# Placing the expert choice and the query rotation elsewhere in VectorE's order

## What was changed

VectorE's expert choice (`choose`) goes from slot 2, ahead of that slot's maxima, to slot 1, behind that slot's maxima. The query products (`rotary_products("q", ...)`) go from ahead of slot 2's maxima to behind them. GpSimd's sum of the two products goes from slot 2 to slot 3 and its lower part from slot 3 to slot 4; ScalarE's upper part goes from slot 3 to slot 4. TensorE makes the gate logits ahead of the transposes of the normalised rows. The amount of work is the same.

```diff
-TURNS = {0: (("out_t", -2), ("max_t", 0)), 1: (("wo", -2), ("un_t", 3), ("gate", -3)),
+TURNS = {0: (("out_t", -2), ("max_t", 0)), 1: (("wo", -2), ("gate", -3), ("un_t", 3)),
...
                     if s == 2 and ok(i + 3):
                         latent_factors(i + 3)
+                    if s == 3 and ok(i + 3):
                         rotate(i + 3, 0)
-                    if s == 3 and ok(i + 3):
+                    if s == 4 and ok(i + 3):
                         lower(i + 3, 0)
...
-                    if s == 3 and ok(i + 3):
+                    if s == 4 and ok(i + 3):
                         upper(i + 3, 0)
...
                     if s == 2 and ok(i + 3):
                         latent_stats(i + 3)
-                        rotary_products("q", 0, i + 3)
-                    if s == 2 and ok(i - 3):
-                        if L and i == 3:
-                            dve.wait_ge(L.rest, 2 * 16)
-                        choose(i - 3)
...
                     if ok(i + 1):
                         maxima(i + 1, s)
+                    if s == 1 and ok(i - 3):
+                        if L and i == 3:
+                            dve.wait_ge(L.rest, 2 * 16)
+                        choose(i - 3)
+                    if s == 2 and ok(i + 3):
+                        rotary_products("q", 0, i + 3)
```

## The program it belongs to

```python
def _L0_ffn_ref(x, ...):                      # x: 16 blocks x 256 tokens x 128
    x = x + mla_attention(rmsnorm(x, norm1_w), Wq, Wdkv, Wuk, Wuv, Wo, ln_g, ln_b)
    x = x + moe(rmsnorm(x, norm2_w), gate_w, gate_b, W1, b1, W2, b2)
    return x
# mla_attention: q = rope(x @ Wq.T); latent = layernorm(x @ Wdkv.T)
#   k = rope(latent @ Wuk.T); v = latent @ Wuv.T; 16 heads of 8; causal softmax; @ Wo.T
# moe: top = argmax(x @ gate_w.T + gate_b) over 4 experts; each token through one expert

x = x + 0.5 * _L0_ffn_ref(_layernorm(x), ...)
x = x + _L0_attn_ref(_layernorm(x), ...)      # 8 heads of 64, one shared key and value
x = x + 0.5 * _L0_ffn_ref(_layernorm(x), ...)
return x
```

## Where the time went without the edit

| | before |
|---|---|
| median of three runs | 1144.93 us |
| profiled execution, its own time | 1143.27 us |
| its span | 1141.5 us |
| granted TensorE clock, mean | 0.992 |
| PE busy in the span | 1091.4 us (96%) |
| DVE busy | 794.7 us (70%) |
| ACT busy | 682.2 us (60%) |
| POOL busy | 636.1 us (56%) |
| PE busy from 60 to 260 us (first latent stage, full pipeline) | 196.66 of 200 us |
| DVE, ACT, POOL busy there | 167.03, 140.52, 168.55 us |

### Its profile

How to read it: one execution, slowest core, us unless ns; L and a number is a source line. 1 busy time by engine, 2 the same in 40 slices (tenths; PEclk the granted TensorE clock), 3 DMA queues, 4 the chain that set the end, 5 groups by cost and what they waited for, 6 DMA issues and landing times.

```text
span 1141.5 us, 28746 instructions
## 1 busy us (share of the span) xinstructions
PE 1091.4 (96%) x9615; PEld 744.4 (65%) x9615; DVE 794.7 (70%) x2362; ACT 682.2 (60%) x1893; POOL 636.1 (56%) x1206
## 2 busy tenths in 40 slices
PE   8999999999999998999999999999999999999995
PEld 4566677676557755777777776556676767655774
DVE  3778888887434437888888887367888888743443
ACT  4257777776612216888888888126777777661221
POOL 6568988986625550122222222557898898662554
PEclk9989999999999999999999999999999999999998
DMA  5433553342055621000000000042343234206461
GB/s 158 104 106 96 162 155 77 91 106 69 31 218 176 216 78 45 1 2 0 0 1 0 0 2 1 20 93 48 70 106 101 75 90 106 70 30 218 145 231 63
DMA packets 54156, 95.91 MB, mean 84 GB/s; under 512 B 5966, under 2 KB 38170, under 8 KB 54032
## 3 DMA queue, kind: packets, MB, share of 16 engines
q1 hardware_dynamic: 47120, 77.27, 24.8%
q0 software_dynamic: 6912, 17.06, 4.0%
HBM read 36.23 MB, written 25.03 MB: 54 GB/s over the span
## 4 chain that ended last, share of the span: by engine, by line
PE 72%; DVE 13%; issue 6%; ACT 4%; POOL 2%; DMA 2%; SPq 0%; ACTq 0%; DVEq 0%; POOLq 0%
PE mla_mxp L875 6%; PE moe_yp L1220 6%; PE moe_hp L1211 6%; PE mla_ov L897 6%; DVE mla_mx L672 6%; PE mqa_ptp L1631 6%; PE mla_mxp L863 5%; PE mla_st L906 4%; PE mqa_ov L1646 4%; PE mla_st L851 4%; PE mqa_s L1615 3%; PE mla_misc L788 3%; PE mqa_misc L1671 3%; ACT mqa_pr L1444 2%; PE mla_mxp L906 2%
## 5 line engine op out<-in xcount | busy, mean ns | idle before, releaser
L511 ACT ACTIVATE mla_pr<-mla_st 128x512 f32<-128x512 f32 x384 | 208.2, 594 | 123.4 <-PE mla_st L851 123.1
L672 DVE TENSOR_REDUCE mla_mx<-mla_mxp 128x2 f32<-128x512 f32 (+1 forms) x384 | 246.4, 682 | 44.3 <-PE mla_mxp L875 40.4
L439 POOL TENSOR_SCALAR_AFFINE_SELECT mla_pr<-mla_pr 128x256 f32<-128x256 f32 (+1 forms) x384 | 179.5, 486 | 59.7 <-ACT mla_pr L511 54.3
L1444 ACT ACTIVATE mqa_pr<-mqa_s,mqa_nmax 128x256 f32<-128x256 f32 x256 | 118.2, 484 | 0.6
L863 PE MATMUL mla_mxp<-neg,ident_bf 128*128 128x256 bf16 (+1 forms) x384 | 100.6, 313 | 15.6 <-DVE mla_mx L672 14.4
L875 PE MATMUL mla_mxp<-stack 60*128 60x256 f32 (+1 forms) x1024 | 107.5, 309 | 0.0
L875 PEld LDWEIGHTS mla_mxp<-stack 60*128 60x128 f32 x1024 | 72.0, 187 | 44.9 <-issue 34.7
L1147 DVE TENSOR_SCALAR moe_h<-moe_hp,moe_w 128x512 f32<-128x512 f32 x44 | 32.9, 748 | 98.1 <-PE moe_hp L1211 98.1
L1451 ACT ACTIVATE mqa_pt<-mqa_ptp 128x512 f32<-128x512 f32 x128 | 78.1, 610 | 36.8 <-PE mqa_ptp L1631 35.7
L897 PE MATMUL mla_ov<-mla_pr,va 128*32 128x256 f32 (+1 forms) x2048 | 97.8, 332 | 1.8 <-POOL mla_pr L439 1.7
L851 PE MATMUL mla_st<-stack 62*128 62x256 f32 (+1 forms) x1024 | 92.4, 279 | 1.5 <-ACT mla_pr L511 1.5
(11 more groups left out here) (203 smaller groups left out, 2354.0 us busy)
## 6 DMA issues: line engine op xcount, KB each, us to landing
stack<-mla_parts SPq DMA_DIRECT2D x128, 256.0 KB, 4.5
moe_rows<-sorted_rows SPq DMA_DIRECT2D x20, 784.0 KB, 4.5
moe_w<-in_experts SPq DMA_DIRECT2D x22, 578.0 KB, 5.9
sorted_rows<-spare SPq DMA_DIRECT2D x8, 784.0 KB, 3.9
X<-middle SPq DMA_DIRECT2D x3, 512.0 KB, 6.3
moe_rows<-sorted_rows SPq DMA_DIRECT2D x2, 528.0 KB, 4.4
sorted_rows<-mla_rows,mla_pos POOLq DMA_INDIRECT x64, 2.7
middle<-moe_o,moe_ids POOLq DMA_INDIRECT x44, 2.8
```

The lines of the kernel that those rows point to most:

```text
L439: ins = pool.affine_select(out=view, in_=view, compare_op=ALU.is_ge, fill=0.0, base=0, pattern=[[0, heads], [1, P]], channel_multiplier=-1)
L511: act.activation(pr[:, 2 * v + half, :], st[half][:, :], ACT.Exp, scale=MSCALE)\
L672: dve.tensor_reduce(mx[b % 2][:, t, half * HH + h:half * HH + h + heads], heads_of(mxp[half], v), AX.X, ALU.max, negate=True).then_inc(S.m ...
L1444: ins = act.activation(pr[:, h % PR4, t, :], sp_[p % 2][m][:, t * SEQ:(t + 1) * SEQ], ACT.Exp, bias=nmax[:, h, t:t + 1], accum_out=sums[:, ...
```

## Forecast, written ahead of the run

The prediction took TensorE to bound the latent stages: 20 steps times 0.6 us lost is 12 us, less some 3 us gained in the others, so 1144.9 + 9 = 1154 us, range 1141 to 1165.

## Measured

Change in run time: +3.6%.

| | before | after |
|---|---|---|
| median | 1145.26 us (4 runs) | 1184.64 us (4 runs) |
| ratio | | 1.0364, 95% interval 1.0267 to 1.0461 |
| profiled execution, its own time | 1143.27 us | 1182.74 us |
| its span | 1141.5 us | 1181.0 us |
| granted TensorE clock, mean | 0.992 | 0.979 |

The kernel became slower by 39 us. The last line of the table is the distance between two successive transposes of the maxima on TensorE, with the pipeline full. The steps of the first latent stage after the change, from 94.08 us on, are 17.70, 18.93, 17.74, 17.77, 17.75, 20.44, 18.88, 17.79, 17.74, 20.45 us; before they lay between 16.55 and 16.75.

The account below looks back on a forecast made before the run.

Parts of the forecast that it names:

- its wait for the maxima of slot 2: TensorE's wait ahead of the next mask products, some 0.22 us a step; ending it gains at most 7 us over 32 steps.
- The statistics end later: On VectorE, the choice comes between slot 1's maxima and the latent statistics, which then end about 1.0 us later.
- GpSimd has no gap: GpSimd starts its latent factors at 151.03, behind the statistics, and works without a gap to the masks ending at 160.30.
- the slack at the value products: GpSimd's masks end at 160.30, TensorE starts the value products needing them at 160.63: 0.33 us of slack.
- The delay is 1.0 us, so 0.6 us a step is lost.: Statistics one microsecond later, less 0.33 of slack, make TensorE wait about 0.6 us a step, 0.5 to 0.9.
- 20 steps pay: Choice and latent statistics meet in 10 steps in each of two stages: 20 times 0.6 is 12 us lost.
- 3 us gained in the others: Steps where choice and latent statistics do not meet gain some 3 us, set against the 12 us lost.
- The lower part meets the later upper part: How the query's lower part meets the later upper part sets the loss a step between 0.5 and 0.9 us.
- The strongest way to the other side: GpSimd absorbs the delay in small gaps, masks arrive in time; only the removed wait counts, 20 to 32 times 0.22: about 1139 us.

## Afterwards

### Why the prediction was wrong

The direction, slower, and the path were foreseen, though with more weight on a change within 1% (0.52) than on slower by over 1% (0.42): the forecast was 1154 us with a range to 1165; measured were 1184.64 us against 1145.26, ratio 1.0364 (1.0267 to 1.0461). The main cause is the place of the expert choice on VectorE (`choose`): it stands ahead of the latent statistics (`latent_stats`), and from there a chain runs over GpSimd's factors and masks to TensorE's value products, and by the next maxima back to the choice. With the choice alone moved ahead of the statistics, all else as before, the step of the pipeline went from 16.56 to 17.72 us and the kernel took 1167.72 us; with the choice alone put back in the changed kernel it took 1155.46 us.

- **TensorE bounds the latent stages, and its wait for the maxima of slot 2 is worth 7 us at most.** True before. After the change TensorE isn't the limit any more, so the saving never came: with the pipeline full those waits did go (2.9 to 0.8 us from 60 to 260 us; 14.4 to 11.0 in the whole run), but TensorE's waits for the latents and the masks grew from 1.7 to 32.9 us.
- **The statistics end later, GpSimd has no gap, and the slack at the value products is 0.33 us.** Right. GpSimd's stretch from factors to masks took 9.27 us before and 9.26 us after, and TensorE waited 0.36 us a step for the masks. But the prediction had the whole loss as this one wait, and it isn't. Waits of 0.48 and 0.68 us for the latents lie earlier in the same step and take up part of the same delay. Only the sum around the cycle gives the step: 2.46 us from the start of the choice to GpSimd's factors, 9.26 to the end of the masks, 0.15 to TensorE's value products, 4.69 to the maxima of slot 1 and 1.21 for these, in all 17.77 us.
- **The delay is 1.0 us, so 0.6 us a step is lost.** This is the first step that failed. The delay was 1.40 us (from 1.06 to 2.46 between the maxima of slot 1 and GpSimd's start), and the step grew by 1.19 us, twice the estimate. The prediction carried the duration of the choice, about 1.07 us, from its old place. In the new one it runs beside GpSimd's mask instructions, and its multiplication, two SBUF inputs of 8 elements, took a median of 511 ns instead of 168. With one input in PSUM it took 166 ns, the step fell to 17.42 us and the kernel to 1176.53 us. The Trainium skill has this on the page "SBUF — State Buffer", section "Who interferes with whom": a VectorE instruction with two SBUF inputs contends with a GpSimd instruction that reads SBUF. These rows agree. The rest of the miss is slack that was smaller than assumed: 0.15 of the 0.33 us stayed as the hand-over between the engines, so that 1.40 less 0.18 us, about 1.2, reached the step; and 1.0 less 0.33 is 0.67, which the prediction took as 0.6.
- **20 steps pay, less 3 us gained in the others.** The count of steps held, ten in each stage. With the clock kept up (in the kernel with two matmuls added in a wait of TensorE) nine of them took about 17.77 us and the last 17.33, instead of about 16.57; over both stages that is 23 us. The 3 us weren't gained but lost: the three steps ahead of the ten took 49.1 us together at full clock instead of 47.4. They were as long with the choice put back, so the other moves lengthen them and not the choice.
- **The clock was not in the sum at all.** This is the second step that failed. Steps of 18.9 and 20.4 us had half the granted clock (1.2 GHz instead of 2.4) for a part of them, behind stretches in which TensorE waited. Two added matmuls of 512 columns in the longest of these waits, 0.68 us a step, left the undisturbed step as it was and brought the clock from 0.979 to 0.992 and the time from 1184.64 to 1172.32 us: 12.3 us by the medians, 10.4 by the profiled spans. A longer step alone doesn't bring this loss each time: with only the choice moved, the step was 17.71 us and TensorE's waits for the latents 8.1 us instead of 23.5, and two of four executions kept a clock of 0.990 or more. On the page "TensorE: Matmul & The Clock Gate" of the Trainium skill, section "What's actually happening", the gate is described as throttled by default and released by activity; the added matmuls agree with the second half, as the clock stayed up with them.
- **The lower part meets the later upper part, 0 to 0.3 us.** With the choice put back and the other moves kept, the kernel took 1155.46 us, ratio 1.0105 (1.0067 to 1.0143): a step of 16.95 us, in which GpSimd waited 0.38 us for ScalarE's upper part ahead of the masks. By themselves the moves other than the choice's cost 10 us. Beside the moved choice they add little to a full step, 17.75 against 17.71 us, and some 3.3 us in the steps ahead.

The account of the 39.4 us: about 12 by the clock (10 to 15 by how it is measured), about 23 by 20 longer steps, and some 3.3 by the steps ahead of them; about 1 us stays open. The strongest way to the other side, that GpSimd takes up the delay in small gaps, didn't occur.

One forecast of the study fell too. Letting GpSimd make the masks ahead of the row factors was to give 1172 to 1180 us and gave 1210.94. The full-clock step did fall, from 17.75 to 17.32 us, but the waits for the latents stayed (9.6 and 12.7 us in all), the clock fell to half in most steps (mean 0.943), and in three of the twenty steps a choice instruction was held for 1.15 us. Why the clock falls more often there wasn't tried.

### What to carry to other kernels

When a small piece of work is moved off one engine's critical block, look at what now stands behind it, follow that chain over every engine until it comes back to the piece, and add up the round: the step is the longest round, and the wait that a profile shows at its end is less than the loss. A duration read at the old place holds only with the same neighbours on the other engines. On a TensorE that is nearly always busy, price new waits twice, once as time and once as a lower clock behind them.

### What the runs showed of the hardware

- A VectorE multiplication of two 128x8 SBUF tensors took a median of 168 ns where GpSimd ran an instruction on 128x2 elements beside it, and 511 ns beside GpSimd's mask instruction on 128x512 (153.50 to 154.01 us, GpSimd's ended at 153.99); with one input in PSUM it took 166 ns. A comparison whose second input is a repeated column waited 1.15 us through two mask instructions in a row (155.76 to 156.91, theirs from 155.67 to 156.88). Yet the same comparison at 153.30 us took 0.17 us, across the change from one mask instruction (634 ns, from 152.77) to the next. What decides between the two is open.
- TensorE's granted clock went from full to half in a stage in which it was busy 185.50 of 200 us, with waits of 0.4 to 0.7 us. The same kernel spread with it: 1181.63 us at 0.978, 1198.93 us at 0.963. Filling 0.4 us of idle a step held the clock at 0.990 to 0.995 in all four executions (1169.55 to 1172.70 us).
